# Layer 0's experts: weights split once into resident f16 halves, copied on chip for each unit

**Profile.** The page is one execution under the profiler, slowest core; times in us unless marked ns, Lnnn a source line. Parts: engine busy times, 40 slices in busy tenths (PEclk is TensorE's granted clock), DMA queues, the critical chain, the costliest instruction groups (busy, mean ns, idle before and its releaser), DMA issues.

```text
span 509.1 us, 9168 instructions
## 1 busy us (share of the span) xinstructions
PE 443.1 (87%) x3546; PEld 310.6 (61%) x3546; DVE 414.8 (81%) x902; ACT 241.4 (47%) x422; POOL 54.8 (11%) x69
## 2 busy tenths in 40 slices
PE   2999998999789996800299999999999999999997
PEld 1447998989337963300058987666656655566666
DVE  6879989896578847999853489997798999899786
ACT  5669655564464117998345455336323422422110
POOL 2050000000553001800053000000000000000000
PEclk9999999999999998955589998999999999999999
DMA  7980997850134002403311004391891100000000
GB/s 208 418 324 2 301 345 260 329 196 1 43 109 181 1 1 83 133 32 124 124 50 45 2 0 143 124 320 34 305 316 52 63 7 12 5 6 7 6 5 27
DMA packets 22321, 60.38 MB, mean 119 GB/s; under 512 B 2851, under 2 KB 5286, under 8 KB 22150
## 3 DMA queue, kind: packets, MB, share of 16 engines
q1 hardware_dynamic: 21840, 59.69, 34.0%
q10 hardware_dynamic: 438, 0.11, 0.1%
HBM read 57.56 MB, written 1.18 MB: 115 GB/s over the span
## 4 chain that ended last, share of the span: by engine, by line
PE 37%; DVE 14%; issue 2%; ACT 1%; DVEq 0%; ACTq 0%
PE bk L697 13%; PE bk L705 7%; PE bk L742 5%; PE bk L579 2%; DVE XT L1638 2%; PE bk L625 2%; DVE RA L1666 1%; DVE RA L1458 1%; DVE X L1626 1%; DVE WK L1492 1%; PE bk L729 1%; PE bk L717 1%; PE bk L595 1%; DVE QS L1366 1%; PE bk L608 1%
## 5 line engine op out<-in xcount | busy, mean ns | idle before, releaser
L697 PE MATMUL bk<-X,RB 128*128 128x512 f16 x384 | 94.6, 383 | 0.3 <-DVE X L1626 0.3
L987 ACT ACTIVATE X<-RA 128x512 f16<-128x512 f32 x64 | 40.2, 630 | 100.9 <-DVE RA L1666 83.6
L1638 DVE SCALAR_TENSOR_TENSOR XT<-bk,WK,XT 128x128 f32<-128x128 f32 x192 | 67.1, 349 | 6.0 <-PE bk L742 0.8
L697 PEld LDWEIGHTS bk<-X,RB 128*128 128x128 f16 x384 | 37.1, 99 | 41.7 <-issue 1.1
L705 PEld LDWEIGHTS bk<-RB,X 128*128 128x128 f16 x768 | 48.8, 99 | 15.4 <-issue 0.6
L705 PE MATMUL bk<-RB,X 128*128 128x128 f16 x768 | 53.8, 220 | 0.0
L385 PE MATMUL bk<-X,RC 128*128 128x128 f16 x768 | 48.1, 219 | 3.2 <-DVE RC L1101 2.2
L385 PEld LDWEIGHTS bk<-X,RC 128*128 128x128 f16 x768 | 45.1, 98 | 5.5 <-issue 3.7
L1626 DVE TENSOR_TENSOR X<-RA,X 128x512 f16<-128x512 f32 x64 | 43.8, 685 | 1.3 <-ACT X L987 1.3
L1101 DVE SCALAR_TENSOR_TENSOR RC<-RA,RC 128x1024 f16<-128x1024 f32 x32 | 39.0, 1218 | 6.1 <-ACT RC L807 6.1
L842 ACT ACTIVATE WK<-bk 128x512 f32<-128x512 f32 x48 | 28.5, 595 | 27.2 <-PE bk L385 17.9
(11 more groups left out here) (305 smaller groups left out, 805.4 us busy)
## 6 DMA issues: line engine op xcount, KB each, us to landing
RA<-in_wx SPq DMA_DIRECT2D x32, 768.0 KB, 5.8
RC<-expert_weights SPq DMA_DIRECT2D x22, 256.0 KB, 6.3
X<-in_w SPq DMA_DIRECT2D x8, 512.0 KB, 3.6
RC<-in_w SPq DMA_DIRECT2D x8, 384.0 KB, 5.1
STG<-expert_weights SPq DMA_DIRECT2D x12, 256.0 KB, 6.0
STG<-in_w SPq DMA_DIRECT2D x6, 384.0 KB, 6.7
QT<-expert_weights SPq DMA_DIRECT2D x8, 256.0 KB, 4.6
WBOT<-expert_weights SPq DMA_DIRECT2D x8, 256.0 KB, 4.2
```

Of the source, the lines that this page charges most:

```text
L697: t = e.matmul(BK[m][:, :], P16[:, wp, wo:wo + 128], ZH[:, n % 4, xp, :], start=(e1 == 0 and i == 0), stop=(e1 == 15 and i == 2))
L987: e.activation(ZH[:, r, 0, :], zf[r], ACT.Copy).then_inc(S("z_hi"), 1)
L1638: stt(XT[:, bb_(t_)], bank_o(n)[:, bb_(i)], RW[:, t_, e1:e1 + 1], XT[:, bb_(t_)], ALU.mult, ALU.add).then_inc(S("acc"), 1)
```

**Starting point.**

- median of three executions: 509.73 us
- profiled execution, its own time: 510.83 us
- span of the profiled execution: 509.1 us
- PE busy: 443.1 us (87%)
- DVE busy: 414.8 us (81%)
- ACT busy: 241.4 us (47%)
- read from HBM: 57.56 MB
- first product of the shared stage: 9.20 us
- PE idle for want of another engine, 46 to 122 us: 3.1 us

**Reference program.**

```python
def _gemma_mlp(x, gate_w, up_w, down_w):
    g = jnp.einsum('bsh,hi->bsi', x, gate_w)
    u = jnp.einsum('bsh,hi->bsi', x, up_w)
    return jnp.einsum('bsi,ih->bsh', jax.nn.gelu(g, approximate=True) * u, down_w)
...
rw = softmax(router_logits); w, sel = top_k(rw, 2); w = w / w.sum(-1, keepdims=True)
dense_w = zeros((B, E)).at[arange(B)[:, None], sel].add(w)
out = sum over the 8 experts e of dense_w[:, e] * _gemma_mlp(x, gate[e], up[e], down[e])
out = out + _gemma_mlp(x, shared_gate, shared_up, shared_down)
```

**Modification.** The eight experts are loaded from HBM once, in the shared stage, through five staging buffers; ACT and DVE split them there, gate, up and down weights alike, in 16 pieces of 768 columns, into 48 KB per partition that stay in SBUF (`RES`). Each expert unit then copies its 768 KB of halves by index from `RES` into one of seven slots, SBUF to SBUF, and PE reads the slot directly; `gu_hi` and `gu_lo` are gone. Down products of expert units are in halves, so ACT and DVE split their hidden rows (`h_hi`, `h_lo`). Down products of the first 12 shared units (`FULL`) are in f32, without a split of the hidden rows; the last four stay in halves. Eighteen small f32 products whose result nobody reads come ahead of the shared stage, and eleven f16 ones ahead of the FFN's first products. The wait for `col` and the write of `theta0` move ahead of the first split on DVE. `BSC` moves from `RC` to `WEFF`, and the loads of constants go ahead of the wait for the router's result. Counts of signals follow from this and are left out.

```diff
...
         SHW = STG[:, 0, :]
         W16 = STG[:, 1, :].bitcast(F16)
-        slots = [RA[:, 1536 * i:1536 * i + 1536] for i in range(9)]
-        GU16 = RC[:, 0:3072].bitcast(F16).rearrange("p (r h n) -> p r h n", r=3, h=2)
+        RES = RA[:, 0:12288]
+        RES16 = RES.bitcast(F16).rearrange("p (e h n) -> p e h n", e=8, h=2)
+        slots = [RC[:, 1536 * i:1536 * i + 1536] for i in range(4)] + [RA[:, 12288:13824], SHW, STG[:, 1, :]]
+        STAGES = 5
         L1W = RB[:, 4608:5632]
         L1M = RB[:, 5632:6656]
-        BSC = RC[:, 3072:5120]
+        BSC = WEFF[:, :]
         KRF = RB[:, 7808:8064]
         KR = KRF.rearrange("p (b j) -> p b j", b=16)
         FB = QS[:, 16:52]
...
                 ex[2:2] = [("rs", 0, 0)]
             order += ex
         NU = len(order)
+        SPLITS = {1: (0,), 2: (1, 2), 3: (3,), 4: (4, 5), 5: (6,), 6: (7, 8), 7: (9,), 8: (10, 11), 9: (12,), 10: (13, 14), 11: (15,)}
         real = [k for k in range(NU) if order[k][0] in ("sh", "ex")]
         idx = {k: u for u, k in enumerate(real)}
         UNITS = len(real)
         SHARED, NS = 16, len(slots)
+        FULL = 12
         def slot(u):
             n = u - SHARED
-            return slots[n % NS], f"gx{n % NS}", n // NS + 1
+            i = n % NS
+            return slots[i], f"gx{i}", n // NS + (2 if i < 8 - STAGES else 1 if i < STAGES else 0) + 1
+        def spent(u):
+            return ("down", u + 1) if u < FULL else ("h_lo", u - FULL + 1)
         def pair(k):
             return BK[2 * (k % 3)], BK[2 * (k % 3) + 1]
...
         def tensor(e):
             q = Eng(e, by_home)
+            q.wait_ge("const", 1)
+            for _ in range(14):
+                e.matmul(BK[7][:, 0:128], ONES[:, :], ONES[:, :], start=True, stop=True)
+            q.wait_ge("x_hi", 1)
+            for _ in range(4):
+                e.matmul(BK[7][:, 0:128], ONES[:, :], ONES[:, :], start=True, stop=True)
             def up(k):
                 kind, a, j = order[k]
                 u = idx[k]
...
                     q.wait_ge("sh_lo", j // 2 + 1)
                     q.wait_ge("x_lo", a + 1)
                 else:
-                    q.wait_ge("gu_lo", u - SHARED + 1)
+                    w, sem, fills = slot(u)
+                    w = w.bitcast(F16)
+                    q.wait_ge(sem, 16 * fills)
                     q.wait_ge("x_lo", 4)
                 for half, bank in enumerate(pair(k)):
                     if kind == "sh":
...
                             t = e.matmul(bank[:, :], W16[:, o:o + 128], X16[:, xp, cc(a)], start=(n == 0), stop=(n == 2))
                     else:
                         for jj in range(4):
-                            o = 512 * half + 128 * jj
                             for n, (wp, xp) in enumerate(PASSES):
-                                t = e.matmul(bank[:, bb_(jj)], GU16[:, u % 3, wp, o:o + 128], X16[:, xp, bb_(a)], start=(n == 0), stop=(n == 2))
+                                o = 1536 * wp + 512 * half + 128 * jj
+                                t = e.matmul(bank[:, bb_(jj)], w[:, o:o + 128], X16[:, xp, bb_(a)], start=(n == 0), stop=(n == 2))
                 t.then_inc(S("up"), 1)
             def down(k):
...
                 u = idx[k]
                 g = a if kind == "sh" else a // 4
                 bank = BK[6 + g % 2]
-                if kind == "sh":
-                    q.wait_ge("h_lo", u + 1)
+                if u < FULL:
+                    q.wait_ge("gated", u + 1)
+                    if j == 0 and g >= 2:
+                        q.wait_ge("q_sh", g - 1)
+                    o = 384 * j + 256
+                    t = e.matmul(bank[:, :], SHW[:, o:o + 128], hf[u % 3], start=(j == 0), stop=(j == 3), skip_group_check=True)
+                elif kind == "sh":
+                    q.wait_ge("h_lo", u - FULL + 1)
                     if j == 0 and g >= 2:
                         q.wait_ge("q_sh", g - 1)
                     for n, (wp, xp) in enumerate(PASSES):
                         o = wp * 1536 + 384 * j + 256
                         t = e.matmul(bank[:, :], W16[:, o:o + 128], H16[:, u % 3, xp, :], start=(j == 0 and n == 0), stop=(j == 3 and n == 2), skip_group_check=True)
                 else:
-                    q.wait_ge("gated", u + 1)
+                    q.wait_ge("h_lo", u - FULL + 1)
                     if j == 0 and a % 4 == 0:
                         q.wait_ge(*(("q_sh", g + 3) if g < 2 else ("q", g - 1)))
-                    w, sem, fills = slot(u)
-                    q.wait_ge(sem, 16 * fills)
+                    w = slot(u)[0].bitcast(F16)
                     for jj in range(4):
-                        t = e.matmul(bank[:, bb_(a % 4)], w[:, 1024 + 128 * jj:1152 + 128 * jj], hf[u % 3][:, bb_(jj)], start=(j == 0 and jj == 0), stop=(j == 1 and jj == 3), skip_group_check=True)
+                        for n, (wp, xp) in enumerate(PASSES):
+                            o = 1536 * wp + 1024 + 128 * jj
+                            t = e.matmul(bank[:, bb_(a % 4)], w[:, o:o + 128], H16[:, u % 3, xp, bb_(jj)], start=(j == 0 and jj == 0 and n == 0), stop=(j == 1 and jj == 3 and n == 2), skip_group_check=True)
                 t.then_inc(S("down"), 1)
             def mean(c, bank):
...
             q.wait_ge("x1", 4)
             quant_turn(0)
+            q.wait_ge("fw_lo", 3)
+            for _ in range(11):
+                e.matmul(BK[6][:, :], FW16[:, 0, 0, :], FW16[:, 0, 0:4, :], start=True, stop=True)
             for p in range(24):
...
                 o = 768 * h
                 e.activation(W16[:, o:o + 768], SHW[:, o:o + 768], ACT.Copy, scale=WS).then_inc(S("sh_hi"), 1)
-            def gu_hi(u):
-                w, sem, fills = slot(u)
-                q.wait_ge(sem, 16 * fills)
-                if u - 3 >= SHARED:
-                    q.wait_ge("up", u - 2)
-                e.activation(GU16[:, u % 3, 0, :], w[:, 0:1024], ACT.Copy, scale=WS).then_inc(S("gu_hi"), 1)
+            def expert_hi(i):
+                x, o = i // 2, i % 2 * 768
+                q.wait_ge(f"gx{x % STAGES}", 16 * (x // STAGES + 1))
+                e.activation(RES16[:, x, 0, o:o + 768], slots[x % STAGES][:, o:o + 768], ACT.Copy, scale=WS).then_inc(S("expert_hi"), 1)
             sh_hi(0)
             x_hi(0)
...
                     xn_hi(order[k - 1][1])
                 if k in idx:
                     u = idx[k]
-                    if SHARED <= u + 2 < UNITS:
-                        gu_hi(u + 2)
                     q.wait_ge("up", u + 1)
                     if u >= 3:
                         q.wait_ge("gated", u - 2)
...
                     c = order[k][1]
                     q.wait_ge("cent", c + 1)
                     e.activation(SQ[:, cc(c)], QT[:, cc(c)], ACT.Square).then_inc(S("sq"), 1)
-                if k - 1 in idx and idx[k - 1] < SHARED:
+                if k - 1 in idx and idx[k - 1] >= FULL:
                     u = idx[k - 1]
                     q.wait_ge("gated", u + 1)
-                    if u >= 3:
+                    if u - 3 >= FULL:
                         q.wait_ge("down", u - 2)
                     e.activation(H16[:, u % 3, 0, :], hf[u % 3], ACT.Copy).then_inc(S("h_hi"), 1)
+                for i in SPLITS.get(k, ()):
+                    expert_hi(i)
                 if k < 2:
                     x_hi(2 + k)
                 if k == 23:
...
                 if k - 3 in idx and order[k - 3][0] == "sh" and order[k - 3][2] == 3:
                     g = order[k - 3][1]
                     q.wait_ge("down", idx[k - 3] + 1)
-                    e.activation(QT[:, cc(g)], BK[6 + g % 2][:, :], ACT.Copy, scale=1.0 / WS).then_inc(S("q_sh"), 1)
+                    e.activation(QT[:, cc(g)], BK[6 + g % 2][:, :], ACT.Copy, scale=1.0 if g < FULL // 4 else 1.0 / WS).then_inc(S("q_sh"), 1)
             q.wait_ge("cent", 4)
             e.activation(SQ[:, cc(3)], QT[:, cc(3)], ACT.Square).then_inc(S("sq"), 1)
...
                 o = 768 * h
                 stt(W16[:, 1536 + o:2304 + o], SHW[:, o:o + 768], WS, W16[:, o:o + 768], ALU.mult, ALU.subtract).then_inc(S("sh_lo"), 1)
-            def gu_lo(u):
-                q.wait_ge("gu_hi", u - SHARED + 1)
-                stt(GU16[:, u % 3, 1, :], slot(u)[0][:, 0:1024], WS, GU16[:, u % 3, 0, :], ALU.mult, ALU.subtract).then_inc(S("gu_lo"), 1)
+            def expert_lo(i):
+                x, o = i // 2, i % 2 * 768
+                q.wait_ge("expert_hi", i + 1)
+                stt(RES16[:, x, 1, o:o + 768], slots[x % STAGES][:, o:o + 768], WS, RES16[:, x, 0, o:o + 768], ALU.mult, ALU.subtract).then_inc(S("expert_lo"), 1)
+            q.wait_ge("col", 16)
+            ts(QS[:, 0:1], col("theta"), 0.0, None, ALU.mult).then_inc(S("theta0"), 1)
             sh_lo(0)
             x_lo(0)
-            q.wait_ge("col", 16)
-            ts(QS[:, 0:1], col("theta"), 0.0, None, ALU.mult).then_inc(S("theta0"), 1)
             sh_lo(1)
             x_lo(1)
...
```

(43 more changed lines are left out.)

**Predicted.** TensorE (PE) was taken to set the expert stage's pace, with DMA on the edge. The terms 509.7 - 8 + 4 - 2 - 0.5 gave 503.2 us; the prediction was 503.0 us, range 497.5 to 512.5.

**Effect.** New time over old: 0.984, so faster.

| | before | after |
|---|---|---|
| median | 509.51 us (508.56 to 510.66, 4 runs) | 501.33 us (499.7 to 503.55, 4 runs) |
| ratio of after to before | | 0.984, 95% interval 0.9807 to 0.9873 |
| profiled execution, its own time / span | 510.83 / 509.1 us | 499.7 / 497.9 us |
| read from HBM | 57.56 MB | 38.68 MB |

The kernel is 8.2 us faster by the medians.

What follows compares the result with a forecast made beforehand.

Steps and rivals of the forecast that it cites:

- Down products in halves: 8 us: Expert stage: twelve f16 products replace eight f32 records per unit, 0.35 us less each over 32 units, counted as 8 us.
- The cut from 11 us to 8: Expert stage: up to 11 us saved over 32 units, counted as 8, citing short f16 products and 3.2 us of waits.
- VectorE stays off the path: Expert stage: DVE loses 1.22 us of splitting per unit, gains one pass over 512 columns, so does not set the pace.
- The shared stage: 4 us more: Shared stage: f32 down products in 12 units and 16 split pieces on DVE were charged 4 us.
- 2 us back from the unread products: Shared stage: unread products ahead of it let the first real products run faster, 2 us less.
- the 0.2 to 0.4 us forecast: Shared stage: an f32 down product costs 0.2 to 0.4 us more than three f16 products, in each of 12 units.
- comes level with PE: Shared stage: DVE, busy 2.69 of 4 us, gets 16 pieces for 12 passes dropped and becomes as busy as PE.
- The FFN: 0.5 us: FFN: the eleven unread products ahead of it give perhaps 0.5 us.
- The copies on the edge: Expert stage: at 341 GB/s a 768 KB copy takes 2.3 us, about the new unit's pace, so DMA is on the edge.
- The feared case: Expert stage: copies a third slower than HBM loads, 3.1 us each, set the stage; about 520 us. Slower overall: 0.18.

**Why the prediction was right, and where a step of it was not.**

**The cause of the gain.** The kernel gained 8.2 us (509.51 to 501.33 us), and the place is the expert stage, 7.4 us shorter. It takes two parts of the change together. Down products as twelve f16 products take PE 0.67 us a unit instead of 0.95 us. The weights' residency takes 1.22 us of splitting in each unit off VectorE (DVE), and 1.05 us off ScalarE (ACT). With the f16 products alone (on tiles at hand, so that hidden rows and down weights needed no split; the weights of the up product still split per unit), the stage shrank by 1.0 us and the kernel took 507.37 us; with residency alone, down products in f32, the stage shrank by 3.8 us and the kernel took 506.37 us. Together they give 7.4 us, more than the sum of 4.8; these lengths come from one profiled execution each. Less traffic from HBM (38.68 for 57.56 MB) is not the cause: no wait of PE in the old stage ended with a load. No run takes only VectorE's share of the split away, or only ScalarE's. But in the longest wait, of 2.86 us with the f16 products and the old split, VectorE did small operations for a later stage and then the split that PE waited for.

**Down products in halves: 8 us.** The prediction took 8 us off for putting three f16 passes in place of each f32 down product. The measure, 7.4 us, was close, for a reason that was only half right. The price per unit came from busy times (0.35 us); by starts it is 0.28 us, 9 us over 32 units, and PE's busy time in the stage fell by 8.2 us. The cut from 11 us to 8 was worked out from no row, and that it met what both parts give together was luck. 24 f16 products follow each other in 1.34 us, 0.056 us each. The Trainium skill, "TensorE: Matmul & The Clock Gate", section "Wait — 56ns, not 53.3ns?", gives 55.6 ns from start to start at 128 columns and full clock; the trace agrees.

**"VectorE stays off the path": the step that failed.** The prediction said that TensorE sets the stage's pace and gave no price to taking the split off VectorE. But VectorE was busy for 76.3 of the old stage's 86.6 us, and what it does for the norms and for later stages came on top of its 1.96 us per unit (a split of 1.22 us and a multiply of 0.74 us). That made PE wait in the old stage, and let almost nothing of a faster down product through: with the f16 products and the old split PE idled for 8.6 us instead of 3.3, for 5.9 us of it for those splits, and behind one of these waits the clock fell to 1.2 GHz, which cost some 1.5 us more. So the path was shared, and the credit of 8 us belonged to both parts. The 3.4 us that halves give back as new waits (PE idle 0.8 us with f32 down products, 4.2 us with halves, both resident) were not foreseen either.

**The shared stage: 4 us more, and 2 us back from the unread products.** Both sizes were near. Without the eighteen unread products the stage takes 35.1 us against 32.1 before, 3.0 us more for the 4 us charged; they bring it back to 32.4 us, 2.7 us for the 2 us. An f32 down product takes 0.85 us to the start of the next product, its three f16 passes took 0.65 us: 0.20 us more in each of 12 units, the lower end of the 0.2 to 0.4 us forecast, 2.4 of the 3.0 us. That VectorE "comes level with PE" was right too: it is busy for 31.2 of 32.4 us, PE for 31.8. Twelve down products in f32 are what makes room there; with all of them in halves the stage took 41.8 us and the kernel 509.58 us, where the kernel before took 510.37. Not foreseen: the first product starts 1.1 us later (10.3 for 9.2 us), of which no run isolates the cause. It is 9.8 to 10.3 us in the five kernels that load the experts in this stage, the one without the unread products among them (10.0 us), and 9.1 and 9.2 us in the two that do not.

**The FFN: 0.5 us.** Too small: 1.5 us against before. With the eleven unread products PE runs at 2.4 GHz from the FFN's start, and the first 72 products take 15.4 us instead of 16.9 before and 18.2 when only these eleven are taken out.

**The copies on the edge.** The feared case, copies a third slower than loads from HBM, did not come. From 44 to 48 us, with nothing else in the queues, they move 413 GB/s at a DMA share of 1.01, 1.9 us for 768 KB. The loads from HBM in the old kernel reached 413 GB/s at 1.04, and moved 341 GB/s between 60 and 80 us. PE waits for the copies for only 1.9 us in all. The Trainium skill, "DMA: Bandwidth & Descriptors", section "Where 436 GB/s comes from", says that transfers inside SBUF are bound by the fabric, 435 GB/s, rather than by HBM. The copies' 413 GB/s lie just under that; as the loads from HBM reached the same rate, the traces do not tell the two limits apart. Against a unit of 2.01 us that leaves little room: the share is 0.97 from 60 to 70 us.

The total, 503.0 us predicted (the terms add up to 503.2) and 501.33 measured, is thus close. Predicted against measured in the traces: expert stage 8 and 7.4 us less, everything up to the first expert product 2 and 1.4 us more, FFN 0.5 and 1.5 us less. That is 6.5 us predicted and 7.5 us from the traces, against 8.2 us by the medians.

**What to carry to other kernels.**

When one engine is busy for 96% of a stage and another for 88%, a saving on the first can be worth little until the second is relieved: price both, and look at which operations of the second stand just ahead of the first's waits. Weights whose halves stay on chip, instead of being split again for each use, can pay twice: the splitting engines are relieved, and a faster product on the matrix engine comes through. Where PE is idle ahead of a dense stage, products that nobody reads can spare the real ones a slow start: here 2.4 us ahead of the first stage and 1.5 to 2.8 us ahead of the FFN.

**What the runs showed of the hardware that was not expected.**

A VectorE split of 128x768 takes 0.95 us, but 2.51 us when it starts while GpSimd (POOL) multiplies a 128x1024 f32 tile; in three of the other kernels with resident weights it took 2.70 to 3.00 us. Timeline of the kernel after (start, us, engine, line):

```profile
35.52 2.45 POOL L1750 TENSOR_TENSOR RB<-RB 128x1024 f32<-128x1024 f32 x1 [25.95 <-DMA RB<-in_l1m]
...
36.28 2.51 DVE L1129 SCALAR_TENSOR_TENSOR RA<-RC,RA 128x768 f16<-128x768 f32 x1
```

In the run without the unread products ahead of the FFN the split began just before the multiply, and the multiply was the slower one:

```profile
36.00 0.95 DVE L1127 SCALAR_TENSOR_TENSOR RA<-RC,RA 128x768 f16<-128x768 f32 x1
36.01 3.15 POOL L1748 TENSOR_TENSOR RB<-RB 128x1024 f32<-128x1024 f32 x1 [26.02 <-DMA RB<-in_l1m]
```

In that run the shared stage took 31.7 us instead of 32.4 (its first product also came 0.5 us earlier). The 0.7 us are what the meeting may have cost; no run isolates it.
